# Sampled values weighted head by head on GpSimd behind a one-hot of VectorE

## The chip, the cores and the metric

One core of a Trainium2 chip runs the kernel. The metric is the time of one execution on the device, in microseconds (us), lower is better; runs of the same kernel are told by their median. The engines are TensorE (PE, with its weight loads shown as PEld), VectorE (DVE), ScalarE (ACT), GpSimd (POOL) and SyncE (SP, which issues the DMAs).

## The reference, cut to what matters

Two decoder layers over x of shape (2, 512, 128). What this change touches is the sampled cross attention of the first layer: for each query, head and one of NK = 5 offsets, a place in a context of 77 keys is computed, the two neighbouring values are gathered, and weighted with the interpolation weights and the softmax over the five samples:

```python
sk = 0.5 * (w0 * _gather_pad0(Kh, i0) + w1 * _gather_pad0(Kh, i1))
sv = 0.5 * (w0 * _gather_pad0(Vh, i0) + w1 * _gather_pad0(Vh, i1))
scores = jnp.einsum('bhqd,bhqkd->bhqk', Qh / math.sqrt(HD), sk)
attn = jax.nn.softmax(scores, axis=-1)
ctx = jnp.einsum('bhqk,bhqkd->bhqd', attn, sv)
```

Behind it come the output projection, the residual, a norm and a mixture of experts (a shared one of eight, and two of eight routed ones for each token), then the second layer.

## The kernel before

Tokens lie 128 to a partition tile, NT = 4 tiles for each of B = 2 batches. The gather is done by TensorE: for each of the 32 (batch, head) pairs, called heads n = 0 to 31 here, SP fetches the places of that head, broadcast over partitions, into one of five `oneHot` buffers; VectorE turns them into a one-hot in place (L1040, bf16, 78x2560); TensorE multiplies it with the split keys and values in 60 small matmuls (`gather`, L1568, all recorded at L1417); VectorE multiplies the gathered keys with the query (`dots`, L1049) and reduces them (`sum_dots`, L1054); ScalarE copies the gathered values to `vSam` (L682). `vSam` is a ring of RING = 20 heads.

All engines walk the same loop over n (`for n in range(HEADS)`). VectorE's order within step n is `dots(n-2)`, `one_hot(n)`, `sum_dots(n-2)`, and then the side work that `beside_samples` hangs on n. This side work is cut into numbered steps: `settle(b, k)` for k = 0 to 28 takes batch b from its scores to its routing, and three hand-written tuples say at which n (SETTLE_FIRST for batch 0, SETTLE_HALF for batch 1) or at which slot s of the first batch's experts (SETTLE_AT, the rest of batch 1) each step is issued, by every engine. The steps that matter:

- k = 0, 1, 2 (first eight heads) and 7, 8, 9 (last eight): softmax of the scores; k = 2 and 9 end with writing half of `shares` (L1083).
- k = 3, 4, 10, 11: one quarter (four heads, q = 0 to 3) of `vSam` is multiplied by `shares` on GpSimd (L576, 128x1280).
- k = 5, 6, 12, 13: `sum_values` reduces that quarter on VectorE into `yTok` (L1061) and raises `x_ctxt`.
- k = 14 to 17: transpose, output projection, residual; k = 18 to 21 norm; k = 22 to 27 router. k = 27 on VectorE ends with the slot numbers (L1142, `r_pos`) and the tiles' experts (`r_tiles`).
- k = 28: GpSimd scatters the tokens to their slots in DRAM, eight indirect DMAs (L585).

After the loop every engine goes on to `experts(0, beside_first)`. Its four shared units are a gate and an up matmul on TensorE, a SiLU on ScalarE (unit 0: Tanh), and `hidden_unit` on VectorE (L1212 and L1213 for unit 0, else L1215). VectorE's order there is: slot 0, unit 0, slots 1 and 2, unit 1, slots 3 and 4, unit 2, slots 5 and 6, unit 3, slot 7. The up matmul of unit i waits for the hidden product of unit i - 2 (two PSUM banks, `up_of`, L1662), and the shared output matmuls (`shared_out`) wait for all four. GpSimd runs no slots: after the loop it issues what is left of batch 1's steps in order.

Of the kernel before, what the change touches and what calls it, by code (L numbers as in the profile page):

```python
# [12 lines left out]
ALU = mybir.AluOpType  # L13
# [3 lines left out]
P = 128  # L17
B, S, D = 2, 512, 128
NT = S // P
C = 77  # L20
H, HD = 16, 8
NK = 5
# [11 lines left out]
RING = H + 4  # L34
# [27 lines left out]
def program(nc, d, out):  # L62
    with ExitStack() as ctx:
        def sb(name, shape, dt=F32):
            return ctx.enter_context(nc.sbuf_tensor(name, shape, dt))
# [107 lines left out]
        vSam, at = shared(0, [P, RING, NT, HD * NK * 2])  # L173
# [62 lines left out]
        shares = sb("shares", [P, H * NT, NK, 2])  # L236
# [103 lines left out]
        def tiles_before(nn, i, n):  # L340
# [7 lines left out]
        HEADS, LAG, BUFFERS = B * H, 2, 3  # L348

        PREPARE_AT = (2, 2, 3, 4, 5, 4, 4, 6, 6, 8)  # L350
        SETTLE_FIRST = (9, 9, 10, 10, 10, 12, 13, 17, 17, 18, 18, 18, 20, 21, 22, 22, 23, 25, 25, 26, 27, 27, 28, 29, 29,
                        30, 31, 31, 31)
        SETTLE_HALF = (25, 25, 26, 26, 26, 28, 29)
        SETTLE_AT = (0, 1, 2, 2, 2, 5, 7, 9, 10, 11, 13, 13, 15, 17, 18, 19, 20, 21, 22, 25, 26, 26)
        ROTATIONS = (27, 29, 31, 33, 35, 37, 39, 41, 43)
        READY_AT = (28, 30, 32, 34, 36, 38, 40, 42, 44, 45, 46, 47, 48, 49, 50, 51, 52, 53, 54, 55)

        def beside_samples(n, prepare, settle):

            for k in range(PREPARE):  # L360
                if PREPARE_AT[k] == n:
                    prepare(1, k)
            for k in range(SETTLE):
                if SETTLE_FIRST[k] == n:
                    settle(0, k)
            for k in range(len(SETTLE_HALF)):
                if SETTLE_HALF[k] == n:
                    settle(1, k)

        def beside_experts(s, settle, ready, rotations):  # L370

            for k in range(len(SETTLE_AT)):
                if SETTLE_AT[k] == s:
                    settle(1, len(SETTLE_HALF) + k)
            for k in range(len(ROTATIONS)):
                if ROTATIONS[k] == s:
                    rotations(k)
            for k in range(READY):
                if READY_AT[k] == s:
                    ready(k)  # L380

        def sampled(n):

            a = (4, 6, 0)[n % BUFFERS]
            return psum[:, a:a + 2, :].rearrange("p a (t c) -> p (a t) c", t=2)

        @block.sync
        def _(sp):
# [112 lines left out]
        def _(pool):  # L501
# [13 lines left out]
            def norm(layer, b):  # L515
                rstd_of(ln_moments[b], layer + 1, b, ln_rstd[b])
# [36 lines left out]
            def add_row(stage, b):  # L553

                xb = x[:, b * NT:(b + 1) * NT, :]
                pool.wait_ge(ln_xn[b], (2, 4, 5)[stage])
                if stage == 2:
                    pool.wait_ge(e_weights, 2)
                pool.tensor_tensor(xb, xb, lateRows[:, stage, :].unsqueeze(1).to_broadcast([P, NT, D]),
                                   ALU.add).then_inc(a_based, 1)  # L560
# [4 lines left out]
            add_row(0, 0)  # L565

            def settle(b, k):
                if k in (3, 4, 10, 11):

                    q = (3, 4, 10, 11).index(k)  # L570
                    pool.wait_ge(x_shares, 2 * b + q // 2 + 1)
                    pool.wait_ge(x_vread, b * H + 4 * q + 4)
                    v3 = vSam[:, (b * H + 4 * q) % RING:(b * H + 4 * q) % RING + 4].rearrange(
                        "p h t (e s) -> p (h t) e s", e=HD)
                    w = shares[:, 4 * q * NT:4 * (q + 1) * NT].rearrange("p a k j -> p a (k j)")
                    pool.tensor_tensor(v3, v3, w.unsqueeze(2).to_broadcast([P, 4 * NT, HD, NK * 2]),  # L576
                                       ALU.mult).then_inc(x_shared, 1)
                elif k == 18:
                    norm(2, b)
                elif k == 28:  # L580

                    pool.wait_ge(r_pos, b + 1)
                    pool.wait_ge(r_zero, 16 * B)
                    for i in range(2 * NT):
                        pool.indirect_dma_start(  # L585
                            xD[b], bass.IndirectOffsetOnAxis(ap=slotI[:, b, i:i + 1], axis=0),
                            xn[:, b * NT + i % NT, :], None).then_inc(r_scat, 16)

            def tail(b, k):
# [20 lines left out]
                elif k == 19:  # L610

                    pool.wait_ge(e_kve, 1)
                    if b:
                        pool.wait_ge(e_s, b * H)
                    pool.tensor_tensor(kBlock[:], keT[:, b, :].unsqueeze(1).to_broadcast([P, H, C]),
                                       headMask[:].unsqueeze(2).to_broadcast([P, H, C]), ALU.mult).then_inc(e_kb, 1)

            for n in range(HEADS):
                if n == 2:
                    add_row(0, 1)  # L620
                beside_samples(n, prepare, settle)
            for k in range(len(SETTLE_HALF), SETTLE):
                settle(1, k)
# [8 lines left out]
        def _(act):  # L632
# [44 lines left out]
            def read_values(n):  # L677

                act.wait_ge(x_kread, n + 1)
                if n >= RING:  # L680
                    act.wait_ge(x_ctxt, (n - RING) // 4 + 1)
                act.copy(vSam[:, n % RING].rearrange("p t (e s) -> p t s e", e=HD),  # L682
                         sampled(n)[:, :, NK * 2 * HD:2 * NK * 2 * HD].rearrange(
                             "p t (s e) -> p t s e", e=HD)).then_inc(x_vread, 1)
# [182 lines left out]
        def _(dve):  # L867
            steps = [0]

            def link(ins):  # L870
                steps[0] += 1
                ins.then_inc(dve_step, 1)
                dve.wait_ge(dve_step, steps[0])
# [168 lines left out]
            def dots(n):  # L1042

                b, h = divmod(n, H)
                dve.wait_ge(x_sampled, n + 1)
                dve.wait_ge(x_qtok, b + 1)
                q4 = qTok[:, b, :, HD * h:HD * h + HD].unsqueeze(2).to_broadcast([P, NT, 2 * NK, HD])
                k4 = sampled(n)[:, :, 0:NK * 2 * HD].rearrange("p t (s e) -> p t s e", e=HD)
                dve.tensor_tensor(prod[:], k4, q4, ALU.mult).then_inc(x_kread, 1)  # L1049
# [5 lines left out]

            def sum_values(b, q):

                dve.wait_ge(x_shared, 4 * b + q + 1)
                v = vSam[:, (b * H + 4 * q) % RING:(b * H + 4 * q) % RING + 4]
                o = yTok[:, b, :, 4 * q * HD:4 * (q + 1) * HD].rearrange("p t (h e) -> p h t e", e=HD)  # L1060
                dve.tensor_reduce(o, v.rearrange("p h t (e s) -> p h t e s", e=HD), AX, ALU.add).then_inc(x_ctxt, 1)  # L1061

            def settle(b, k):
# [6 lines left out]
                w = w01[:, b, hs].rearrange("p h t k j -> p (h t k) j")  # L1070
# [7 lines left out]
                elif k in (2, 9):  # L1078
# [4 lines left out]
                    dve.tensor_tensor(shares[:, part].rearrange("p a k j -> p (a k) j"), w,  # L1083
                                      flat[3].rearrange("p a k -> p (a k)").unsqueeze(2).to_broadcast(
                                          [P, NT * NO // 2, 2]), ALU.mult).then_inc(x_shares, 1)
                elif k in (5, 6, 12, 13):
                    sum_values(b, (5, 6, 12, 13).index(k))
                elif k == 17:
                    dve.wait_ge(x_y, b + 1)
# [295 lines left out]
            for n in range(HEADS):  # L1385
                if n >= LAG:
                    dots(n - LAG)
                one_hot(n)
                if n >= LAG:
                    sum_dots(n - LAG)  # L1390
                if n == 0:
                    attended(1)
                elif n == 1:
                    norm_apply(1, 1)
                beside_samples(n, prepare, settle)
# [4 lines left out]
            def beside_first(s):  # L1400
                beside_experts(s, settle, ready, rotations)
# [13 lines left out]
        def _(pe):  # L1415
# [152 lines left out]
            def gather(n):  # L1568

                b, h = divmod(n, H)  # L1570
                if n >= BUFFERS:
                    pe.wait_ge(x_kread, n - BUFFERS + 1)
                    pe.wait_ge(x_vread, n - BUFFERS + 1)
                pe.wait_ge(x_hot, n + 1)
                o = sampled(n)
                for t in range(NT):
                    for kk in range(NK):
                        dst = o[:, t, 0:4 * NK * HD].rearrange("p (v s e) -> p v s e", v=2, s=NK)[:, :, kk, :]
                        at = kk * S + t * P
                        for part in range(3):  # L1580
                            ins = mm(dst, oneHot[0:CP, n % SLOTS, at:at + P], kvS[:, b, part, h], part == 0, part == 2)
                ins.then_inc(x_sampled, 1)
# [402 lines left out]
```

## Time and profile before

| what | us |
|---|---|
| median of 3 runs (484.77 to 488.11) | 486.73 |
| the profiled execution, its time on the device | 488.91 |
| its span in the profile | 487.1 |
| PE busy in the span, share | 348.5, 72% |
| DVE busy, share | 310.5, 64% |
| ACT busy, share | 137.9, 28% |
| POOL busy, share | 100.5, 21% |

The time on the device is the span and what lies around it. Busy shares are means over stages with different limits: the stretch in which the 32 heads are sampled runs from 40.8 us (first one-hot) to 152 us of the span. In a profile row, "idle before <-X" is the time an engine stood still before the instruction and what ended it; PEclk is the granted TensorE clock, 1.00 being 2.4 GHz and 0.50 being 1.2 GHz.

### The profile page before, as it was taken

How to read it: one execution, taken by the hardware profiler on the slowest of the kernel's cores; microseconds unless marked ns; L12 is line 12 of the kernel's file. 1: busy time of each engine (PE TensorE's matmuls, PEld its weight loads, DVE VectorE, ACT ScalarE, POOL GpSimd, SP SyncE). 2: the span in 40 equal slices, each digit the busy share in tenths (PEclk: the TensorE clock that was granted, in tenths of full speed). 3: DMA queues.
4: the chain of work that ended last, by engine and by line, in shares of the span. 5: the costliest groups of instructions: out<-in, count | busy, mean ns of one | idle time of the engine just before them, and what ended most of it. 6: DMA issues, size and time to landing. Idle time of an engine off the chain costs nothing.

```text
span 487.1 us, 9667 instructions
## 1 busy us (share of the span) xinstructions
PE 348.5 (72%) x3875; PEld 282.1 (58%) x3875; DVE 310.5 (64%) x724; ACT 137.9 (28%) x284; POOL 100.5 (21%) x100
## 2 busy tenths in 40 slices
PE   6987994748455778879858999916766265896255
PEld 3666884748353577878458799714436144575134
DVE  5667789999996446974305235417524989385785
ACT  2210132312223124333203423404670121273121
POOL 4433004040505510600322021162010302000100
PEclk9876555555555898989979999977998665599585
DMA  8908343534305824862562576010000000000000
GB/s 236 288 9 231 110 133 113 169 125 134 89 1 170 305 74 162 289 192 87 168 254 79 189 261 217 23 44 0 1 1 0 0 1 7 16 1 1 1 1 22
DMA packets 26346, 51.22 MB, mean 105 GB/s; under 512 B 3403, under 2 KB 18092, under 8 KB 26302
## 3 DMA queue, kind: packets, MB, share of 16 engines
q1 hardware_dynamic: 25278, 48.50, 31.8%
q0 software_dynamic: 1024, 2.10, 1.3%
q8 instruction: 31, 0.51, 0.5%
q14 instruction: 13, 0.11, 0.1%
HBM read 44.92 MB, written 5.67 MB: 104 GB/s over the span
## 4 chain that ended last, share of the span: by engine, by line
PE 41%; DVE 26%; issue 14%; POOL 6%; ACT 6%; DMA 5%; SPq 1%; POOLq 0%; DVEq 0%; ACTq 0%
PE psum L1417 34%; PE psum L1847 2%; PE psum L1832 2%; DMA xSlot<-xD 2%; ACT shared L634 2%; DVE stats L877 2%; POOL xD L585 2%; DVE xn L889 2%; DVE shared L1040 1%; DVE scratch L1049 1%; POOL yGot L597 1%; POOL rstd L513 1%; POOL shared L576 1%; DVE qamax L922 1%; DVE scratch L935 1%
## 5 line engine op out<-in xcount | busy, mean ns | idle before, releaser
L1417 PE MATMUL psum<-shared 78*128 78x32 bf16 (+2 forms) x2142 | 109.2, 208 | 51.1 <-DVE shared L1040 34.8
L1417 PEld LDWEIGHTS psum<-shared 78*128 78x128 bf16 (+1 forms) x2142 | 91.5, 118 | 59.1 <-issue 25.3
L1417 PE MATMUL psum<-xgT,wR 128*128 128x128 f32 x480 | 63.6, 288 | 2.3 <-ACT xgT L634 1.6
L1215 DVE TENSOR_TENSOR hidden<-gSilu,psum 128x512 f32<-128x512 f32 x37 | 25.3, 685 | 60.2 <-PE psum L1417 58.8
L1417 PEld LDWEIGHTS psum<-xgT,wR 128*128 128x128 f32 x480 | 60.7, 204 | 3.1 <-issue 2.1
L1040 DVE TENSOR_SCALAR shared<-shared,loc 78x2560 bf16<-78x2560 bf16 x32 | 40.0, 1251 | 2.1 <-DMA shared<-placesD 2.1
L512 POOL TENSOR_SCALAR varEps<-moments 128x4 f32<-128x4 f32 x14 | 3.8, 271 | 166.0 <-DVE moments L880 166.0
L682 ACT COPY shared<-psum 128x320 f32<-128x320 f32 x32 | 22.7, 736 | 51.3 <-DVE scratch L1049 51.1
L1417 PE MATMUL psum<-wR,hidden 128*128 128x128 f32 x240 | 32.8, 280 | 3.6 <-DVE hidden L1215 2.6
L634 ACT ACTIVATE shared<-psum 128x384 f32<-128x384 f32 (+2 forms) x68 | 24.8, 397 | 34.8 <-PE psum L1870 23.3
L576 POOL TENSOR_TENSOR shared<-shared,shares 128x1280 f32<-128x1280 f32 x8 | 23.2, 2920 | 48.7 <-DVE shares L1083 48.7
L1417 PEld LDWEIGHTS psum<-wR,hidden 128*128 128x128 f32 x240 | 29.5, 193 | 5.1 <-DVE hidden L1215 3.6
L738 ACT ACTIVATE gSilu<-psum 128x512 f32<-128x512 f32 x37 | 22.1, 597 | 33.7 <-PE psum L1417 32.0
L597 POOL DMA_INDIRECT yGot<-yD,slotI x16 | 15.3, 958 | 46.0 <-DMA yD<-ySlot 41.7
L585 POOL DMA_INDIRECT xD<-xn,slotI x16 | 16.6, 1036 | 37.4 <-DVE slotI L1142 33.1
L1832 PE MATMUL psum<-ident,shared 128*128 128x128 f32 x96 | 17.2, 293 | 9.3 <-ACT shared L634 9.2
L1344 DVE TENSOR_REDUCE peak<-psum 128x4 f32<-128x308 f32 x32 | 15.1, 471 | 13.4 <-PE psum L1417 13.3
L807 ACT ACTIVATE shared<-shared 128x308 f32<-128x308 f32 x32 | 14.7, 460 | 28.7 <-DVE shared L1347 27.6
L1832 PEld LDWEIGHTS psum<-ident,shared 128*128 128x128 f32 x96 | 12.3, 149 | 18.0 <-ACT shared L807 10.5
L634 ACT ACTIVATE ySlot<-psum 128x128 f32<-128x128 f32 x30 | 8.3, 275 | 49.6 <-PE psum L1417 49.6
L889 DVE TENSOR_SCALAR xn<-x,moments,rstd 128x128 f32<-128x128 f32 x48 | 17.0, 416 | 7.6 <-POOL rstd L513 7.5
L1417 PE MATMUL psum<-xT,wS 128*128 128x512 f32 x32 | 17.7, 703 | 5.0 <-ACT shared L682 5.0
(241 smaller groups left out, 564.7 us busy)
## 6 DMA issues: line engine op xcount, KB each, us to landing
wR<-in_wE SPq DMA_DIRECT2D x30, 768.0 KB, 4.5
shared<-placesD SPq DMA_DIRECT2D x32, 400.0 KB, 3.9
xD<-ySlot SPq DMA_DIRECT2D x2, 960.0 KB, 9.4
yD<-ySlot SPq DMA_DIRECT2D x30, 64.0 KB, 4.2
xSlot<-xD SPq DMA_DIRECT2D x6, 256.0 KB, 4.4
wS<-in_wS SPq DMA_DIRECT2D x1, 768.0 KB
x<-in_x SPq DMA_DIRECT2D x2, 256.0 KB, 2.9
out<-x SPq DMA_DIRECT2D x8, 64.0 KB, 1.6
```

Source lines behind the costliest of these rows:

```text
L576: pool.tensor_tensor(v3, v3, w.unsqueeze(2).to_broadcast([P, 4 * NT, HD, NK * 2]), ALU.mult).then_inc(x_shared, 1)
L585: pool.indirect_dma_start(xD[b], bass.IndirectOffsetOnAxis(ap=slotI[:, b, i:i + 1], axis=0), xn[:, b * NT + i % NT, :], None).then_inc(r_s ...
L597: pool.indirect_dma_start(yGot[:, i // NT, i % NT, :], None, yD[b], bass.IndirectOffsetOnAxis(ap=slotI[:, b, i:i + 1], axis=0)).then_inc(r ...
L634: return act.activation(dst, src, ACT.Identity, **kw)
L682: act.copy(vSam[:, n % RING].rearrange("p t (e s) -> p t s e", e=HD), sampled(n)[:, :, NK * 2 * HD:2 * NK * 2 * HD].rearrange("p t (s e) - ...
L738: act.activation(gSilu[:, n % 2, :], g, ACT.Silu).then_inc(m_silu, 1)
L889: ins = dve.tensor_scalar(xn[:, b * NT + t, :], x[:, b * NT + t, :], moments[:, b, t, 0:1], rstd[:, b, t:t + 1], ALU.subtract, ALU.mult)
L1040: dve.tensor_scalar(hot, hot, loc[0:CP, 0:1], None, ALU.is_equal).then_inc(x_hot, 1)
L1215: dve.tensor_tensor(h, gSilu[:, n % 2, :], u, ALU.mult).then_inc(m_h, 1)
L1344: link(dve.tensor_reduce(peak[:, n % 2, :], s3, AX, ALU.max))
L1417: return pe.matmul(o, lhsT, rhs, start=start, stop=stop)
L1832: ins = pe.transpose(bank[pb[j % len(pb)]][:, k * P:k * P + P], prob[:, n % 3, k * P:k * P + P], ident[:])
```

## The change

The weighting of the 32 heads is dealt out anew. Batch 0: heads 0 to 7 one by one on GpSimd, head m at step m + 11, each time after `x_hot` says that the one-hot of that step is done; quarters q = 2 and 3 (k = 10, 11) on VectorE. Batch 1: heads 16 to 19 one by one on GpSimd at steps 27 to 30; q = 1 (k = 4) and q = 3 (k = 11) as four-head instructions on GpSimd; q = 2 (k = 10) on VectorE. The steps of batch 0 from k = 12 on are hung one head earlier, `sum_values` of q = 0 and 1 later; of batch 1, k = 4 and 5 move to step 31 and k = 6 to slot 1 of the experts.

```diff
-        SETTLE_FIRST = (9, 9, 10, 10, 10, 12, 13, 17, 17, 18, 18, 18, 20, 21, 22, 22, 23, 25, 25, 26, 27, 27, 28, 29, 29,
-                        30, 31, 31, 31)
-        SETTLE_HALF = (25, 25, 26, 26, 26, 28, 29)
-        SETTLE_AT = (0, 1, 2, 2, 2, 5, 7, 9, 10, 11, 13, 13, 15, 17, 18, 19, 20, 21, 22, 25, 26, 26)
+        SETTLE_FIRST = (9, 9, 10, 10, 10, 15, 19, 17, 17, 18, 18, 19, 19, 20, 21, 21, 22, 24, 24, 25, 26, 26, 27, 28, 28,
+                        29, 30, 30, 31)
+        SETTLE_HALF = (25, 25, 26, 26, 31, 31)
+        SETTLE_AT = (1, 0, 1, 2, 2, 2, 5, 7, 9, 10, 11, 13, 13, 15, 17, 18, 19, 20, 21, 22, 25, 26, 26)
...
+        def weighted_at(n):
+            return n + 11 if n < H // 2 else n + 11 if H <= n < H + 4 else None
+
+        def shared_count(b, q):
+            return {(0, 0): 4, (0, 1): 8, (1, 0): 12, (1, 1): 13, (1, 3): 14}.get((b, q))
...
+        def weighting(n, heads):
+            v3 = vSam[:, n % RING:n % RING + heads].rearrange("p h t (e s) -> p (h t) e s", e=HD)
+            w = shares[:, n % H * NT:(n % H + heads) * NT].rearrange("p a k j -> p a (k j)")
+            return v3, v3, w.unsqueeze(2).to_broadcast([P, heads * NT, HD, NK * 2])
...
             def settle(b, k):
-                if k in (3, 4, 10, 11):
+                if b and k in (4, 11):
                     q = (3, 4, 10, 11).index(k)
+                    if q == 1:
+                        pool.wait_ge(x_hot, HEADS)
                     pool.wait_ge(x_shares, 2 * b + q // 2 + 1)
                     pool.wait_ge(x_vread, b * H + 4 * q + 4)
...
+                    pool.tensor_tensor(*weighting(b * H + 4 * q, 4), ALU.mult).then_inc(x_shared, 1)
...
+            def weigh_head(n, m):
+                pool.wait_ge(x_hot, n + 1)
+                pool.wait_ge(x_shares, 2 * (m // H) + 1)
+                pool.wait_ge(x_vread, m + 1)
+                pool.tensor_tensor(*weighting(m, 1), ALU.mult).then_inc(x_shared, 1)
...
+                for m in range(HEADS):
+                    if weighted_at(m) == n:
+                        weigh_head(n, m)
                 beside_samples(n, prepare, settle)
...
             def sum_values(b, q):
-                dve.wait_ge(x_shared, 4 * b + q + 1)
+                if shared_count(b, q):
+                    dve.wait_ge(x_shared, shared_count(b, q))
...
+                elif k == 10 or (b == 0 and k == 11):
+                    dve.wait_ge(x_shares, 2 * b + 2)
+                    dve.wait_ge(x_vread, b * H + 4 * (k - 8) + 4)
+                    link(dve.tensor_tensor(*weighting(b * H + 4 * (k - 8), 4), ALU.mult))
```

## Rows read from the trace of the kernel before

**Rows 1.** The page's costliest groups: busy, mean ns, idle before and its releaser.
```profile
L1417 PE MATMUL psum<-shared 78*128 78x32 bf16 (+2 forms) x2142 | 109.2, 208 | 51.1 <-DVE shared L1040 34.8
L1040 DVE TENSOR_SCALAR shared<-shared,loc 78x2560 bf16<-78x2560 bf16 x32 | 40.0, 1251 | 2.1 <-DMA shared<-placesD 2.1
```
**Rows 2.** Busy time by stretch: PE, PEld, DVE, ACT, POOL, then PEclk, DMA share, GB/s.
```profile
84.00:145.00 61.00, 37.19 (x1128) 35.61 (x1124) 58.38 (x106) 15.31 (x24) 13.34 (x6) 0.50 0.36 104
```
**Rows 3.** Timeline of DVE (start, duration, instruction): end of step 10, steps 11, 12, 14, 15.
```profile
75.53 0.49 DVE L1083 TENSOR_TENSOR shares<-shared,scratch 128x320 f32<-128x320 f32 x1
...
76.34 3.13 DVE L1040 TENSOR_SCALAR shared<-shared,loc 78x2560 bf16<-78x2560 bf16 x1
...
80.32 2.41 DVE L1040 TENSOR_SCALAR shared<-shared,loc 78x2560 bf16<-78x2560 bf16 x1
...
88.06 0.88 DVE L1040 TENSOR_SCALAR shared<-shared,loc 78x2560 bf16<-78x2560 bf16 x1
...
89.77 0.87 DVE L1040 TENSOR_SCALAR shared<-shared,loc 78x2560 bf16<-78x2560 bf16 x1
```
**Rows 4.** POOL's pair at 76.10, and each of its two instructions (min/median/max ns).
```profile
76.10 5.94 POOL L576 TENSOR_TENSOR shared<-shared,shares 128x1280 f32<-128x1280 f32 x2 [27.12 <-DVE shares L1083]
```
```profile
L576 POOL TENSOR_TENSOR shared<-shared,shares x2: 2694/2990/3287, 76.1 to 78.8; 128x1280 f32<-128x1280 f32 x2
```
**Rows 5.** Timeline of PE in bare steps.
```profile
89.08 5.96 PE L1417 MATMUL psum<-shared 78*128 78x32 bf16 x205 [1.34 <-DVE shared L1040]
```
**Rows 6.** Timeline: DVE instructions beside one POOL instruction, at two places.
```profile
47.71 1.26 POOL L559 TENSOR_TENSOR x<-x,lateRows 128x512 f32<-128x512 f32 x1 [0.93 <-DVE xn L889]
48.08 1.58 DVE L1040 TENSOR_SCALAR shared<-shared,loc 78x2560 bf16<-78x2560 bf16 x1
...
410.69 1.42 POOL L559 TENSOR_TENSOR x<-x,lateRows 128x512 f32<-128x512 f32 x1 [7.69 <-DVE xn L889]
411.02 1.47 DVE L935 SCALAR_TENSOR_TENSOR scratch<-shared 128x352 f32<-128x352 f32 x1
412.53 0.53 DVE L937 TENSOR_TENSOR scratch<-scratch 128x352 f32<-128x352 f32 x1
```
**Rows 7.** Timeline of DVE: a product of two operands in SBUF, 1120 elements.
```profile
217.82 1.32 DVE L939 TENSOR_TENSOR scratch<-scratch 128x1120 f32<-128x1120 f32 x1
```
**Rows 8.** Timeline at the end of the sampling: DVE, then POOL's scatter and last pair.
```profile
144.53 0.87 DVE L1040 TENSOR_SCALAR shared<-shared,loc 78x2560 bf16<-78x2560 bf16 x1
...
147.62 0.17 DVE L1129 TENSOR_SCALAR tiles<-psum 128x8 f32<-128x8 f32 x1 [1.82 <-PE psum L1417]
...
150.10 0.49 DVE L1049 TENSOR_TENSOR scratch<-psum,shared 128x320 f32<-128x320 f32 x1
```
```profile
149.81 1.24 POOL L585 DMA_INDIRECT xD<-xn,slotI  x1 [17.38 <-DVE slotI L1142]
...
160.14 5.36 POOL L576 TENSOR_TENSOR shared<-shared,shares 128x1280 f32<-128x1280 f32 x2
```
**Rows 9.** Timeline of the shared units of the first experts: PE, then DVE.
```profile
152.52 9.91 PE L1417 MATMUL psum<-xT,wS 128*128 128x512 f32 x16 [5.02 <-ACT shared L682]
165.02 3.65 PE L1417 MATMUL psum<-wS,hidden 128*128 128x128 f32 x16 [2.59 <-DVE hidden L1215]
```
```profile
157.71 0.31 DVE L1080 TENSOR_REDUCE scratch<-scratch 128x32 f32<-128x160 f32 x1
...
159.21 0.68 DVE L1215 TENSOR_TENSOR hidden<-gSilu,psum 128x512 f32<-128x512 f32 x1
...
162.89 1.49 DVE L1061 TENSOR_REDUCE yTok<-shared 128x128 f32<-128x1280 f32 x1 [1.38 <-POOL shared L576]
164.29 0.68 DVE L1215 TENSOR_TENSOR hidden<-gSilu,psum 128x512 f32<-128x512 f32 x1
```
**Rows 10.** Busy time by stretch, columns as in rows 2: TensorE's clock rises, and is low again.
```profile
158.00:158.50 0.50, 0.50 (x2) 0.21 (x2) 0.43 (x3) 0.48 (x1) 0.50 (x1) 0.83 0.74 246
...
166.00:168.00 2.00, 2.00 (x12) 2.00 (x11) 1.02 (x1) 0.00 (x0) 0.00 (x0) 0.50 1.02 287
```

More of the change, by code:

```diff
@@ L567, in settle @@
             def settle(b, k):
-                if k in (3, 4, 10, 11):
+                if b and k in (4, 11):
                     q = (3, 4, 10, 11).index(k)
+                    if q == 1:
+                        pool.wait_ge(x_hot, HEADS)
                     pool.wait_ge(x_shares, 2 * b + q // 2 + 1)
                     pool.wait_ge(x_vread, b * H + 4 * q + 4)
[L573 to L577, printed above, removed]
+                    pool.tensor_tensor(*weighting(b * H + 4 * q, 4), ALU.mult).then_inc(x_shared, 1)
                 elif k == 18:
```

## The prediction

> **What bounds the kernel now.** I read the page's costliest groups first, then the table by stretch, the timelines of VectorE, GpSimd and TensorE, and last the stretches of the clock. TensorE's largest group, the gather matmuls, stood idle 51.1 us, 34.8 of it until a one-hot of VectorE was done [rows 1]. The table of busy time by stretch says what that means: from 84 to 145 us VectorE was busy 58.38 of 61 us and TensorE 37.19 [rows 2]. So the sampling stage is bound by VectorE, and what one instruction there gives or takes moves the end. The one-hots have a mean of 1251 ns, and VectorE's timeline shows why: a lone one takes 0.87 us, but those of steps 11 and 12 took 3.13 and 2.41 [rows 1, 3]. GpSimd's pair of weightings lay beside them. Its first instruction ran 76.10 to 78.79; the one-hot began at 76.34 and ended at 79.47, 0.68 behind it. The second ended at 82.08 and the second one-hot at 82.73, 0.65 behind; this weighting itself took 3.29 where the first took 2.69 [rows 3, 4]. One weighting and one one-hot exclude each other. A single GpSimd addition does the same: it ended at 48.97, the one-hot at 49.66, 0.69 behind [rows 6]. `sum_dots` and `dots`, a reduce and a product with one operand in PSUM, keep their 0.48 and 0.49 there.
>
> **The gap that the change aims at.** In a bare step the next one-hot starts 1.71 after the last (88.06, 89.77), so 0.84 behind its end, and would end 1.71 behind that end [rows 3]. A GpSimd instruction started 0.08 behind the end (as the first pair behind L1083: 75.53 + 0.49, then 76.10 [rows 3, 4]) and d long ends at 0.08 + d, and the one-hot at 0.08 + d + 0.68 at the earliest. There is no delay up to d = 0.95. TensorE takes 5.96 x 60 / 205 = 1.74 us a head in bare steps [rows 5], about VectorE's 1.71, and keeps up.
>
> **The cost of each part, on VectorE's chain.**
>
> 1. Three pairs of blocked one-hots go (76.10 is one; the other two have the same 5.94 us). Each pair costs 3.13 + 2.41 - 2 x 0.87 = 3.80 [rows 3]. Gain 11.4.
> 2. k = 10 and 11 of batch 0 now are VectorE products of 1280 elements with both operands in SBUF. The trace has none; one of 1120 took 1.32 [rows 7], and the reduce over 1280 elements took 1.49 [rows 9]. I take 1.49, and 0.04 for the linked wait: 2 x 1.53 = 3.1 lost. Bounds 2 x 1.36 and 2 x 1.8.
> 3. `sum_values(1, 1)` leaves the sampling for slot 1: start to start 1.4 (162.89 to 164.29 [rows 9]). Gain 1.4 here, taken up below.
> 4. Twelve head weightings of 320 elements. 512 elements took 1.26 [rows 6] and 1280 took 2.69 [rows 4]: 1.86 ns an element and 0.31 fixed, so d = 0.91. A quarter of the whole instruction, 0.67, is the lower bound, the 512-element 1.26 the upper. At 0.91 the one-hots behind bare steps (11 to 14, 16, 27) lose nothing; at 1.26 six of them lose 0.31 each, 1.9 in all. At steps 17, 18 and 29, softmax or router products with both operands in SBUF meet the head instead. Such an instruction was held too: 352 elements took 1.47 beside a GpSimd addition and 0.53 after it [rows 6]. I put 0.45 at step 17 and 0.25 for 18 and 29: 0.7 lost, bounds 0 and 2.6.
>
> Sum: 11.4 - 3.1 + 1.4 - 0.7 = 9.0 us earlier at the end of the sampling. The steps hung one head earlier change the order and not the sum: each wait (under 1 us around the first residual, and the 1.82 before L1129 [rows 8]) keeps its producer at the same distance.
>
> Weighed against this, the Trainium skill, GPSIMD Engine Reference, section 4.1 Engine selection, wants an elementwise product on VectorE. By it the three quarters that go head by head would cost 3 x 1.53 = 4.6 of the bound engine instead of my 0.7; the trace has both prices for 1280 elements near enough (2.69 and about 1.49), and the rule holds only where GpSimd's time isn't free. Its section 3.1 gives about 2.6 cycles an element; as an estimate that is 0.69 us for 320, before dispatch, and the sum would be some tenths better than mine.
>
> **What is given back in the experts.** Let E be the start of the first gate matmul (152.52 before [rows 9]). Before, the one-hot of step 31 came first and k = 27 behind it. Now k = 27 lies in step 30 and the one-hot of 31 behind it. Measured from the end of one-hot 30: r_cnt wait 2.22, k = 27 2.48 (147.62 to 150.10 [rows 8]), dots and one-hot 31 1.27 from start to end, sum_dots and `sum_values(1, 0)` about 1.8, the last dots and sums 1.5, and the ACT copy to E 0.9: together 10.2. GpSimd starts its scatter 4.41 behind that end (149.81 less 144.53 + 0.87 before [rows 8]), needs 10.33 for the eight DMAs (149.81 to 160.14), and only then comes the four-head k = 4, 2.7: done at 17.45, which is E + 7.25.
>
> VectorE comes to k = 6 (`sum_values(1, 1)`) at slot 1 at E + 5.2 (157.71 [rows 9]) and waits 2.1 for it. Queued behind are the reduce 1.4, k = 9 with 1.6 and k = 10 with 1.53. k = 9's two products meet GpSimd's k = 11, which runs from E + 7.3 to E + 10.0: 0.5 more, as in [rows 6]. Hidden unit 1 ends near E + 13.0 instead of E + 7.4 (it started at 159.21 [rows 9]). The up matmul of unit 3 waits for it: TensorE has done all else by E + 8.9 and idles 4. The clock had fallen to 0.50 after the 2.59 us of idleness before 165.02 [rows 9, 10], so I take that matmul at its slow 1.7 (eight such matmuls took the 9.91 us at a clock that rose after 5.5 [rows 9, 10]: 1.7 each before, 0.86 behind). Then hidden unit 3 starts at E + 15.1 and the shared output at E + 15.9; before it was E + 12.5 (165.02). Lost 3.4. With no meeting of k = 9 and a fast matmul it is 2.5; with the clock low 3 us longer than before, 5.
>
> From there on TensorE's order rules as before. The scatter is done earlier relative to its reader, the expert weights too, and `sum_values(1, 3)` is ready before its transposes, so the rest moves as a whole.
>
> **Sum.** 9.0 - 3.4 = 5.6 us. The profiled execution, span 487.1 and time 488.91, would become 481.5 and 483.3. It stood 2.2 above the median, so the median goes from 486.73 to 481.1.
>
> **The rivals.**
>
> - A. The head instructions outlast the gap (d near 1.26): 1.9 more, gain 3.7, 483. For it speaks that no row has so small a weighting, against it that this fit would need a fixed 0.67 at 320 elements, where 512 leave 0.31 [rows 4, 6].
> - B. The stall in the experts costs more, because TensorE's clock stays low through the shared output: gain about 3, 483.7. The clock rose 5.5 us behind the first start, and behind the second, at 165.02, it was still at 0.50 up to 168 [rows 9, 10]; a start behind a longer idle time can do worse.
> - C. The stall costs little, since what is ahead of hidden unit 3 was waiting before already (1.38 and 2.59 us [rows 9]): gain 7 to 9, 478.5. Against it: four pieces now queue ahead of unit 1, not of unit 3.
> - D. Slower: each head instruction has a fixed cost so large that it holds the one-hot behind it nearly like a four-head one. With d at 2.7 six bare one-hots lose 1.75 each and four other steps about 1.1: 15 lost, 496. It decides from about d = 1.6 on, where the 5.6 are gone; 512 elements in 1.26 [rows 6] speak against it.
> - E. The change does not do what it says: the wait on `x_hot` is met late, the instruction slides into the next one-hot, and the blocking stays, spread thin: 487. The 0.08 us from L1083 to GpSimd [rows 3, 4] speaks against it.
>
> **How the numbers follow.** Forecast 0.48 (479.5 to 482.7), A 0.17, B 0.12, C 0.16, D 0.03, E 0.04. From C down to A and B up, and the bounds of the terms, the range is 477.5 to 484.5. A measurement of this kernel tells about 1% (4.9 us) from no change, so faster begins at 481.9: C and seven tenths of the forecast, 0.50. Within 1%: A, B, E and the rest of the forecast, 0.47. Slower: 0.03.
>
> **What would show it.** Right: one-hots of 0.87 us from step 11 on, mean below 0.95; GpSimd's heads at 0.9; E near 143.5; VectorE waiting 2 us for GpSimd at slot 1; TensorE idle about 4 us before the up matmul of unit 3. Wrong: one-hots of 1 to 1.2 (A), shared output matmuls slow for over 4 us (B), no idle TensorE there (C). The forecast fails above all if the sampling turns out bound by something that the blocked one-hots covered, as TensorE's 1.74 a head or the DMA of the places, which would show as waits before `dots` or the one-hots.

## The result, and the profile after

Over 20 runs each, the changed kernel has a median of 484.71 us (480.80 to 487.71) and the kernel before 487.11 (484.08 to 490.88); the ratio is 0.9942 with a 95% interval of 0.9918 to 0.9966. Here and below the ratio comes, with its interval, from the comparison of the runs and is not the quotient of the two medians, which lie 2.4 us apart. It stands for 2.8 us gained (1.7 to 4.0), half of the 5.6 forecast; the median lies just outside the forecast's range. The profiled execution has a span of 485.9 us and a time of 487.71.

The costliest groups of the page after, against [rows 1]:

```profile
L1444 PE MATMUL psum<-shared 78*128 78x32 bf16 (+2 forms) x2142 | 109.1, 207 | 46.5 <-DVE shared L1062 29.9
L1062 DVE TENSOR_SCALAR shared<-shared,loc 78x2560 bf16<-78x2560 bf16 x32 | 28.6, 895 | 2.0 <-DMA shared<-placesD 2.0
L635 POOL TENSOR_TENSOR shared<-shared,shares 128x320 f32<-128x320 f32 x12 | 9.7, 812 | 53.7 <-DVE shared L1062 53.7
```

The one-hots (now L1062) take 28.6 us in all where they took 40.0: 11.4 less, to the tenth what the first term said. But TensorE's wait for them fell by less than 5. A head weighting lasts 0.81 us.

VectorE's timeline at step 11 against [rows 3] (step 12 has 0.87 too), then a product that the change put on it (L1112), and the places where it lost something that it did not lose before:

```profile
78.55 0.87 DVE L1062 TENSOR_SCALAR shared<-shared,loc 78x2560 bf16<-78x2560 bf16 x1
...
91.64 0.81 DVE L1096 TENSOR_TENSOR scratch<-scratch,shared 128x320 f32<-128x320 f32 x1
...
96.77 1.49 DVE L1112 TENSOR_TENSOR shared<-shared,shares 128x1280 f32<-128x1280 f32 x1
...
119.31 1.12 DVE L911 TENSOR_SCALAR xn<-x,moments,rstd 128x128 f32<-128x128 f32 x4 [0.61 <-POOL rstd L527]
...
130.16 0.19 DVE L1127 TENSOR_REDUCE rstat<-psum 128x4 f32<-128x32 f32 x1 [1.63 <-PE psum L1444]
```

The softmax product of step 17 (L1096) is held to 0.81 by a head weighting, as forecast. The norm waits 0.61 for GpSimd, and the router 1.63 for TensorE's logits, where it waited 0.24 before. That row of the kernel before:

```profile
136.85 0.19 DVE L1100 TENSOR_REDUCE rstat<-psum 128x4 f32<-128x32 f32 x1 [0.24 <-PE psum L1417]
```

GpSimd's side, from the timeline: the reciprocal root of the norm, the first DMA of the scatter, and the two four-head weightings behind it:

```profile
117.53 1.66 POOL L527 TENSOR_TENSOR rstd<-varEps,minusHalf 128x4 f32<-128x4 f32 x1
...
141.75 1.69 POOL L597 DMA_INDIRECT xD<-xn,slotI  x1 [3.54 <-DVE slotI L1169]
...
152.35 2.72 POOL L589 TENSOR_TENSOR shared<-shared,shares 128x1280 f32<-128x1280 f32 x1
158.17 4.01 POOL L589 TENSOR_TENSOR shared<-shared,shares 128x1280 f32<-128x1280 f32 x1 [3.10 <-DVE shares L1106]
```

And the shared units, VectorE and TensorE, against [rows 9]:

```profile
155.10 1.49 DVE L1084 TENSOR_REDUCE yTok<-shared 128x128 f32<-128x1280 f32 x1 [2.29 <-POOL shared L589]
...
158.12 1.49 DVE L1112 TENSOR_TENSOR shared<-shared,shares 128x1280 f32<-128x1280 f32 x1
159.65 1.28 DVE L1242 TENSOR_TENSOR hidden<-gSilu,psum 128x512 f32<-128x512 f32 x2
```
```profile
160.39 2.07 PE L1444 MATMUL psum<-xT,wS 128*128 128x512 f32 x2 [3.66 <-DVE hidden L1242]
163.31 3.78 PE L1444 MATMUL psum<-wS,hidden 128*128 128x128 f32 x16 [0.85 <-DVE hidden L1242]
```

The first gate matmul started at 147.55. This is the stall of the forecast: VectorE waits 2.29 us for the weighting behind the scatter, hidden unit 1 starts at 159.65, TensorE idles 3.66 us and starts the shared output at 163.31.

**How to compare.** The first 70 us of two executions differ, also where the kernels are the same up to there: this one reached the one-hot of step 10 at 75.34, the one before at 73.13, and over all profiles of the table below it lies between 71.19 and 75.80. So spans of single profiles say little here, and I measure from the one-hot of step 10: to E (first gate matmul of the experts), from E to S (first shared output matmul), and from S to R (VectorE's sum of the shared output with x, at 170.94 before and 169.43 after). Differences of starts of timeline rows, in us; the last column is the span less R:

```
kernel                    10 to E   E to S   S to R    sum    to before   ratio (95%)                 R to end
before                      79.39    12.50     5.92   97.81                                            316.2
changed                     72.21    15.76     6.12   94.09     -3.72     0.9942 (0.9918 to 0.9966)    316.5
e12_changed_again           72.14    15.77     7.23   95.14     -2.67     0.9941 (0.9910 to 0.9972)    314.0
e1_reduce_late              72.17    13.11     5.91   91.19     -6.62     0.9855 (0.9803 to 0.9907)    316.2
e2_no_hot_wait              73.77    15.77     7.16   96.70     -1.11     0.9961 (0.9928 to 0.9994)    313.6
e3_router_later             71.46    17.00     6.84   95.30     -2.51     0.9932 (0.9896 to 0.9968)    313.8
e4_before_no_weighting      68.83    12.50     5.65   86.98    -10.83     0.9781 (0.9730 to 0.9831)    319.4
e5_filled_and_late          72.31    11.69     5.27   89.27     -8.54     0.9864 (0.9822 to 0.9905)    316.0
e6_no_products              69.21    15.74     6.98   91.93     -5.88     0.9875 (0.9837 to 0.9913)    313.4
e7_fill_only                72.40    13.05     5.76   91.21     -6.60     0.9895 (0.9844 to 0.9945)    319.0
e8_two_heads                73.44    15.77     6.46   95.67     -2.14     0.9916 (0.9884 to 0.9948)    313.3
e9_stall_filled             72.17    15.42     5.70   93.29     -4.52     0.9898 (0.9838 to 0.9957)    315.7
e10_best_filled             72.41    11.68     5.28   89.37     -8.44     0.9870 (0.9825 to 0.9916)    316.5
e11_before_filled           79.41    12.41     4.54   96.36     -1.45     0.9973 (0.9941 to 1.0005)    315.1
```

The sum's difference and the ratio tell the same in every row within about 2 us. The last column isn't the same everywhere: it runs from 313.3 to 319.4 us, and it moves with the granted clock behind R, which is taken up at the end of the experiments. The comparison up to S doesn't depend on it.

### The profile page after: what moved, and what is told of

Its sections match the earlier page's. It is cut to its first block, busy times and chain, and to the rows that moved or that the text cites. A ratio compares the mean times of both kernels' runs of the same rounds, so it can differ in the third digit from the quotient of the medians.

```text
span 485.9 us, 9683 instructions
## 1 busy us (share of the span) xinstructions
PE 353.2 (73%) x3875; PEld 284.1 (58%) x3875; DVE 305.6 (63%) x727; ACT 138.0 (28%) x284; POOL 94.0 (19%) x106
## 4 chain that ended last, share of the span: by engine, by line
PE 33%; DVE 24%; ACT 6%; issue 5%; POOL 4%; DMA 3%; SPq 1%; POOLq 0%; DVEq 0%; ACTq 0%
PE psum L1444 27%; PE psum L1859 2%; DMA xSlot<-xD 2%; PE psum L1874 2%; ACT shared L656 2%; POOL yGot L609 1%; DVE xn L911 1%; DVE scratch L957 1%; DVE stats L899 1%; DVE scratch L959 1%; DVE shared L950 1%; DVE hidden L1242 1%; DVE qamax L944 1%; DVE x L1258 1%; DVE shared L963 1%
## 5 line engine op out<-in xcount | busy, mean ns | idle before, releaser
L1062 DVE TENSOR_SCALAR shared<-shared,loc 78x2560 bf16<-78x2560 bf16 x32 | 28.6, 895 | 2.0 <-DMA shared<-placesD 2.0
L1444 PE MATMUL psum<-xT,wS 128*128 128x512 f32 x32 | 19.0, 741 | 6.0 <-DVE hidden L1242 3.7
L635 POOL TENSOR_TENSOR shared<-shared,shares 128x320 f32<-128x320 f32 x12 | 9.7, 812 | 53.7 <-DVE shared L1062 53.7
```

The source lines that it names most:

```text
L1062: dve.tensor_scalar(hot, hot, loc[0:CP, 0:1], None, ALU.is_equal).then_inc(x_hot, 1)
L1444: return pe.matmul(o, lhsT, rhs, start=start, stop=stop)
```

## The experiments

The theory after the first profile: the sampling won 7.2 us instead of 9.0, since waits came out from under the blocked one-hots; the experts gave back 3.3 to S, and possibly more behind it by a low clock. The edits are to the changed kernel unless said otherwise; the diffs show the lines that matter.

**The stall at slot 1.** The reduce k = 6 moves from slot 1 to slot 7.

```diff
-        SETTLE_AT = (1, 0, 1, 2, 2, 2, 5, 7, 9,
+        SETTLE_AT = (7, 0, 1, 2, 2, 2, 5, 7, 9,
```

> The changed kernel with one step moved: sum_values(1, 1), k = 6, goes from slot 1 to slot 7 of the experts. Theory (the missing time is split: about 1.8 us less won in the sampling than predicted, because waits came out from under the blocked one-hots, and 3.3 us given back because VectorE waits at slot 1 for GpSimd's k = 4 behind the scatter): the wait of 2.29 us and the reduce of 1.4 leave the way of hidden unit 1. k = 9's two products then meet GpSimd's k = 4 and lose up to 1.5, so hidden unit 1 starts about 2 us earlier than in the changed kernel (E + 10 instead of E + 12.1, E being the start of the first gate matmul) and the shared output matmuls start near E + 13.8 instead of E + 15.8. Time about 2 us under the changed kernel, ratio to before 0.990. Rival (the slot 1 wait is no cost, since TensorE has slack there): ratio stays 0.994 and the shared output stays at E + 15.8.

E to S fell from 15.76 to 13.11 us and the ratio to 0.9855, more than expected. The theory holds: the stall is dear, one moved reduce takes 2.65 us of it, and the interval (0.9803 to 0.9907) lies clear of that of the changed kernel. The meeting that was foreseen is there too. GpSimd's k = 4 ran from 149.86 to 152.58, and VectorE's timeline has:

```profile
150.60 2.17 DVE L1105 TENSOR_TENSOR scratch<-scratch 128x160 f32<-128x160 f32 x1
```

A softmax product that takes 0.33 takes 2.17 us until GpSimd's k = 4 has ended.

**The wait on x_hot.**

```diff
             def weigh_head(n, m):
-                pool.wait_ge(x_hot, n + 1)
...
-                    if q == 1:
-                        pool.wait_ge(x_hot, HEADS)
```

> The changed kernel without the waits of GpSimd on x_hot: each head weighting starts as soon as its shares and values are there, so heads 0 to 7 run in one burst behind step 10 and heads 16 to 19 in another behind step 26. Theory (one-hot and weighting exclude each other, and the wait puts the weighting into the gap): three or four one-hots of the first burst and two of the second meet a weighting and are held up to 0.8 us each; about 2 to 2.5 us slower than the changed kernel, ratio 0.998 to 0.999, one-hots with a maximum of 1.3 to 1.7 us. Rival (what helps is only that the instructions are short, the order is worth nothing): held one-hots lose under 0.1 us each, ratio 0.994.

GpSimd did eight heads in one burst, and the one-hots beside it were held. From the timelines of GpSimd and VectorE:

```profile
77.44 8.55 POOL L632 TENSOR_TENSOR shared<-shared,shares 128x320 f32<-128x320 f32 x8 [27.13 <-DVE shares L1103]
```
```profile
79.77 1.29 DVE L1059 TENSOR_SCALAR shared<-shared,loc 78x2560 bf16<-78x2560 bf16 x1
```

Six one-hots took 1.25 to 1.30 us, 0.4 more each and about 2.4 in all; E came only 1.56 later than in the changed kernel, since the logits wait shrank from 1.63 to 1.21 and the softmax product of step 17 met no head any more. So the order has a worth, about 1.5 us in the profile; in the ratios (0.9961 against 0.9942) the intervals overlap, and it isn't shown there. Most of the 11.4 us comes from the instruction being short, not from the wait in front of it.

**The gap.** Six weightings of two heads instead of twelve of one. The counts that `sum_values` waits for are halved with them, and each weighting waits for the values of two heads.

```diff
-            return n + 11 if n < H // 2 else n + 11 if H <= n < H + 4 else None
+            return n + 12 if n % 2 == 0 and (n < H // 2 or H <= n < H + 4) else None
...
-                pool.tensor_tensor(*weighting(m, 1), ALU.mult).then_inc(x_shared, 1)
+                pool.tensor_tensor(*weighting(m, 2), ALU.mult).then_inc(x_shared, 1)
```

> The changed kernel with the twelve head weightings joined to six of two heads (640 elements), at steps 12, 14, 16, 18, 28 and 30. Theory (one-hot and weighting exclude each other; a weighting may last up to 0.95 us behind a one-hot at no cost): an instruction lasts about 1.44 us (from 0.81 for 320 and 2.70 for 1280), and the one-hots of steps 13, 15 and 17 last 0.87 + 0.49 = 1.36 us, those of 29 and 31 stay at 0.87; E about 1.3 us later than in the changed kernel, ratio 0.997. Rival (they only slow each other a little while both run): held one-hots under 1.1 us, ratio 0.994.

```profile
81.91 1.45 POOL L635 TENSOR_TENSOR shared<-shared,shares 128x640 f32<-128x640 f32 x1 [2.47 <-DVE shared L1062]
```
```profile
82.67 1.37 DVE L1062 TENSOR_SCALAR shared<-shared,loc 78x2560 bf16<-78x2560 bf16 x1
```

The weighting lasted 1.45 and ended at 83.36, the one-hot at 84.04, 0.68 behind: the rule of the gap to the hundredth. The three held one-hots took 1.27, 1.37 and 1.37; E came 1.23 later. The ratio, 0.9916, isn't above that of the changed kernel; its interval reaches to 0.9948. The profile carries this, the times don't.

**The router's wait.** Steps k = 23 to 27 of batch 0 one head later.

```diff
-        ... 24, 24, 25, 26, 26, 27, 28, 28, 29, 30, 30, 31)
+        ... 24, 24, 25, 26, 26, 27, 29, 29, 30, 31, 31, 31)
```

> The changed kernel with the router steps of batch 0 (k = 23 to 27) one head later, as before. Theory: VectorE's wait of 1.63 us for the router logits in step 28 shrinks to about 0.2, so E comes 1.4 us earlier; but the one-hot of step 31 is again ahead of k = 27, the scatter starts only 2.7 us ahead of E instead of 5.8, so GpSimd's k = 4 is done near E + 10.3 and VectorE waits about 5 us at slot 1. Net 1 to 2 us slower than the changed kernel, ratio 0.997. Rival (the wait for the logits is what ate the gain, and the experts do not care): 1.4 us faster, ratio 0.991.

Half a miss. The wait did not shrink to 0.2: it became 0.99 us ahead of a `dots`, and E came only 0.75 earlier. TensorE's timeline has the transposes and the logits between the gathers there, nearly without idle time, so it seems to be full for these two steps. The experts did as foreseen: VectorE waited 3.53 us at slot 1, E to S rose to 17.00. The sum is worse by 0.2 to 1.2 than in the two profiles of the changed kernel, the ratio (0.9932) the same. Moving the wait about wins nothing; it must be filled.

**The ceiling.** To the kernel before: the six weightings in the sampling cut to a sixteenth.

```diff
+                    nn = 4 * NT if b and q > 1 else 1
+                    v3, w = v3[:, 0:nn], w[:, 0:nn]
```

> The kernel before with six of its eight GpSimd weightings (those inside the sampling) cut to one sixteenth of their elements; 15 of 16 tile-heads of these quarters stay unweighted, so this is the work left out. It measures the ceiling of the change: all six one-hots free and nothing put on VectorE. Theory: one-hots of 0.87 us throughout, 11.4 us less on VectorE's chain, less some 1.4 to 2 us of waits for the router that the blocked one-hots of steps 27 and 28 had covered; the experts as before, since the pair behind the scatter is untouched. Gain 9.5 to 10 us, ratio 0.980. Rival (the sampling is bound by TensorE's 1.74 us a head or by the places' DMA as soon as one-hots are free): gain 5 us or less, ratio above 0.989, with waits before dots or one-hots in most steps.

As expected: 10.56 us to E, ratio 0.9781. With nothing added to VectorE, 11.4 less 0.8 for the logits wait (1.06 instead of 0.24) is what free one-hots are worth. Neither TensorE's pace nor the places' DMA took over: bare steps stay at 1.71 us. The logits wait of this kernel, which keeps the old order of steps:

```profile
128.41 0.19 DVE L1102 TENSOR_REDUCE rstat<-psum 128x4 f32<-128x32 f32 x1 [1.06 <-PE psum L1419]
```

The norm's wait for GpSimd does not appear in it at all. So the freed one-hots account for 0.8 of the 1.4 us by which the logits wait grew in the changed kernel, and for none of the 0.61.

**VectorE's products.**

```diff
-                    link(dve.tensor_tensor(*weighting(b * H + 4 * (k - 8), 4), ALU.mult))
+                    if b:
+                        link(dve.tensor_tensor(*weighting(b * H + 4 * (k - 8), 4), ALU.mult))
```

> The changed kernel without VectorE's two products of batch 0 (k = 10 and 11); its heads 8 to 15 stay unweighted, which is the work left out. Theory (VectorE bounds steps 18 to 20, two products of 1.49 us and their linked waits): E 3.06 us earlier against the one-hot of step 10, 0.9942 becomes 0.988. Rival (TensorE or the places' DMA would take over there): under 2 us.

E came 3.00 us earlier (3.06 expected): these two are paid in full.

**The fill alone.** Batch 1's k = 4 as a VectorE product in step 27; GpSimd's is taken out, and the counts follow.

```diff
-        SETTLE_HALF = (25, 25, 26, 26, 31, 31)
+        SETTLE_HALF = (25, 25, 26, 26, 27, 31)
...
+                elif b and k == 4:
+                    dve.wait_ge(x_shares, 3)
+                    dve.wait_ge(x_vread, H + 8)
+                    link(dve.tensor_tensor(*weighting(H + 4, 4), ALU.mult))
```

> The changed kernel with one part alone: batch 1's k = 4 as a VectorE product in step 27 instead of on GpSimd behind the scatter; k = 6 stays at slot 1. Theory: the wait of 1.63 us for the logits takes the 1.53 us of the product and up to 0.4 us of a meeting with the head weighting of that step, so E comes 0 to 0.5 us later than in the changed kernel; the wait of 2.29 us at slot 1 is gone, hidden unit 1 starts near E + 9.8, the shared output near E + 13.5. About 2 us under the changed kernel, ratio 0.990. Rival: the product costs its full 1.5 us (E later by 1.5), ratio 0.993.

The product took 1.82 us there, held a little by the head weighting of that step, and E came 0.19 later: it lay where VectorE had waited, and was free. E to S was 13.05, as expected (13.5). This shows that the 1.63 is idle time of VectorE and not only a label.

**Both together.**

```diff
-        SETTLE_AT = (1, 0, 1, 2, 2, 2, 5, 7, 9,
+        SETTLE_AT = (0, 0, 1, 2, 5, 2, 7, 7, 9,
```

on top of the edit above.

> The changed kernel with both costs taken out as the theory has them: batch 1's k = 4 becomes a VectorE product in step 27, where VectorE otherwise waits 1.63 us one step later for the router logits; its reduce (k = 6) goes to slot 0, where VectorE waits 2.6 us for unit 0; the reduce k = 12 and the product k = 10 go behind units 1 and 2 (k = 10 to slot 5, k = 12 to slot 7). Theory: E comes 0 to 0.5 us later than in the changed kernel, hidden unit 1 starts near E + 7, the shared output near E + 12, TensorE idle under 2 us before it. Shared output about 7 us earlier against the one-hot of step 10 than before; ratio 0.985, best of all so far by a little. Rival (TensorE is at its own limit around the router steps, so nothing put on VectorE there is free): E comes 1.5 us or more later than in the changed kernel, ratio 0.988 or more.

E + 0.10, E to S 11.69, ratio 0.9864; the sum is 4.8 us under that of the changed kernel's first profile. It is not told apart from e1 by the times.

**The clock.** The granted clock behind S, by stretch from S to R (columns as in [rows 2]): the kernel before, the changed one, and the same once more.

```profile
165.02:170.94 5.92, 5.92 (x38) 5.92 (x39) 1.49 (x2) 0.60 (x1) 0.48 (x1) 0.71 0.76 224
```
```profile
163.31:169.43 6.12, 6.12 (x38) 6.12 (x39) 1.35 (x1) 0.60 (x1) 0.00 (x0) 0.69 0.00 1
```
```profile
163.71:170.94 7.23, 7.23 (x38) 7.23 (x39) 1.34 (x1) 0.60 (x1) 0.00 (x0) 0.58 0.00 1
```

The same 38 matmuls in all three, TensorE busy throughout, and 5.92, 6.12 and 7.23 us. To test that the idle time ahead does this, I gave TensorE four matmuls without use in the stall:

```diff
                     beside(2 * c)
+                    if b == 0 and c == 3:
+                        for _ in range(4):
+                            mm(bank[3], wS[:, 0:P], xT[:, 0, :])
                     mm(up_of(b, c), wS[:, F + c * P:F + c * P + P], xT[:, b, :]).then_inc(m_u, 1)
```

> The changed kernel itself, once more and beside the others. By the theory its stall leaves the clock at 0.50 for longer than the 3.3 us of the kernel before, so that the loss in the experts is 3.3 us to the start of the shared output and 0.2 to 1.2 more behind it: from the first gate matmul to the sum with the residual 21.9 to 23 us, where it was 18.4 before; ratio 0.994. Rival: the clock behind the stall is as short as before, and the ratio is nearer 0.992.

From E to R it is 23.00 us, at the upper end of what was expected, and the ratio is 0.9941.

> The changed kernel with four gate-sized matmuls more (512 columns, their result in a free PSUM bank that nobody reads) ahead of the up matmul of unit 3, where TensorE otherwise idles 3.7 us behind VectorE. Nothing else moves: VectorE's and GpSimd's work and all waits are those of the changed kernel. Theory (part of what the stall costs is the clock that falls in it, which keeps the shared output slow for 3 to 6 us behind it): the granted clock stays at 1.00, the up matmul takes 0.87 instead of 1.7 us, the shared output starts about E + 15.2, and from there to the sum with the residual it is 5.3 us instead of 6.1 to 7.2. Together 1.5 to 2 us under the changed kernel, ratio 0.991. Rival (the clock is set by something else than this idle time): ratio 0.994, clock 0.50 around the shared output as in the changed kernel.

Filled, the up matmul took 1.12 instead of 2.07 us in its rows, S to R 5.70. S came only 0.34 us earlier, at E + 15.42 and not the E + 15.2 of the expectation. The expected clock of 1.00 behind S did not come either: it still fell to 0.50 for some 3 us from S on, behind a last 1.46 us of idleness, as in the kernel before; what went was the longer low stretch. The ratio is 0.9898 with an interval that overlaps the changed kernel's, and the medians of the two, run beside each other, are 484.64 and 484.80; so the times don't show a gain. The idle time right before S doesn't tell by itself what the clock does: e5 idled 2.33 us there and its clock stayed at 1.00, with nothing filled in. The control is the kernel before with three such matmuls ahead of the shared output:

```diff
+                    if b == 0 and t == 0:
+                        for _ in range(3):
+                            mm(bank[3], wS[:, 0:P], xT[:, 0, :])
                     shared_out(b, t)
```

> The kernel before with three such matmuls ahead of the shared output, where TensorE idled 2.59 us and the clock stood at 0.50 for 3.3 us afterwards. Theory of the clock: 1.00 throughout, the shared output and what follows 0.6 us or more faster, but the third matmul may come 0.2 us in the way; ratio 0.998 to 0.999. Rival: no change in the clock behind 165 us, ratio 1.000 or above.

```profile
163.01:167.55 4.54, 4.53 (x38) 4.34 (x39) 1.49 (x1) 0.60 (x1) 0.48 (x1) 1.00 0.79 219
```

1.00 throughout and 4.54 us where it was 5.92; the ratio, 0.9973 (0.9941 to 1.0005), agrees with the 1.4 us and doesn't prove it. Two such matmuls in e5's kernel:

> The kernel of e5_filled_and_late with two such matmuls ahead of the shared output, where TensorE idles 2.33 us. Its clock stayed at 1.00 in the profile anyway, so by the theory the time is that of e5, ratio 0.986; it gains over it only if in other executions the clock falls there. Rival (the matmuls come in the way of the shared output): 0.5 us slower.

0.9870 against 0.9864: no difference, as expected, where the clock stood at 1.00 anyway.

**Behind R.** What a low clock costs up to R is not simply added to the end. The stretch from R + 20 to R + 48 us, in the kernel before and in the changed kernel's second profile:

```profile
190.94:218.94 28.00, 23.70 (x185) 23.12 (x186) 23.62 (x49) 8.40 (x19) 8.41 (x8) 0.88 0.74 241
```
```profile
190.94:218.94 28.00, 22.32 (x198) 21.55 (x199) 25.48 (x52) 9.00 (x20) 8.15 (x8) 1.00 0.76 252
```

The kernel before has 0.88, and so has the changed kernel's first profile: the clock falls twice there. In the second profile and in e2, e3 and e6, the four with 6.8 to 7.2 us from S to R, it stays at 1.00, and from R to the end they take 313.4 to 314.0 us instead of 316.2 (e8, with 6.46 us from S to R, has 0.94 and 313.3). From the one-hot of step 10 to the end, the changed kernel is 3.4 us under the kernel before in its first profile and 4.9 in its second, although the second lost more between S and R. So these profiles show no loss by the clock that lasts to the end. What ties the two stretches together is open.

## Why the prediction was right and wrong

**The sampling, forecast 9.0, measured 7.2.** The first three terms of the sum were right: one-hots 11.4 (page: 40.0 to 28.6), products 3.1 (e6: 3.0), reduce 1.4. The fourth, 0.7 for head weightings in the way, came to 0.3 (at L1096); d was 0.81 and not 0.91. Two gaps ahead of `dots`, 0.10 and 0.04, are not theirs by what the rows show: the first of these `dots` starts 2.09 us behind the start of its gather (79.57, 81.66), and it does the same in e8 (76.36, 78.45), where the first weighting comes a step later. The step that failed is the sentence that the shifted steps change the order and not the sum, since each wait keeps its producer at the same distance. The distance in steps stayed; the distance in time did not. Before, the blocked one-hots of steps 27 and 28 (3.13 and 2.41 us) and the 1.49 us of `sum_values(1, 0)` (at 133.55) lay beside TensorE's transposes and logits and ahead of their reader, and covered them. With them gone the logits came 1.63 us late instead of 0.24: 1.4 lost. e4, with the old order, shows 0.8 of it as the one-hots' part. The other 0.6 is put down to the reduce, which moved to step 31; no run tests that by itself, but e7 shows that a product in the same stretch takes the wait up, so that it is idle time. The norm's 0.61 comes from the new order and not from the one-hots, since e4 doesn't have it: batch 1's first softmax products (120.53 to 122.05 before) stood between the norm's moments and their reader and now stand behind it, and GpSimd's reciprocal root, which ran under them, took 1.66 us beside a one-hot instead of 1.09. 11.4 - 3.1 + 1.4 - 0.3 - 0.1 - 1.4 - 0.6 = 7.3, and 7.18 were measured. The prediction did say that it would fail if the blocked one-hots had covered something; it looked for TensorE's pace and the places' DMA, and it was the router and the norm.

**The experts to S, forecast 3.4, measured 3.26.** Right in place and size: the weighting behind the scatter ended at E + 7.5 (7.25 forecast), unit 1 started at E + 12.1 (about 12.4), S lay at E + 15.76 (15.9). e1, e7 and e5 show the cause. One piece of it was wrong and hidden by another: I let GpSimd's k = 11 start at E + 7.3, but it needs the shares of k = 9 and started at 158.17, E + 10.6. So it did not meet k = 9 but k = 10, which was first, and it was GpSimd that was held (4.01 us), off the path. Most of the 0.5 us that this did not cost were spent by the scatter (10.60 instead of 10.33, its first DMA 1.69 instead of 1.24) and by the matmul that took 2.07 instead of 1.7. That the sum came out so close is partly luck.

**Behind S, forecast nothing, measured 0.2 and 1.3 up to R.** "From there on the rest moves as a whole" left out what rival B had named: the clock stays low for longer. The five kernels that carry the whole stall unfilled (changed, e2, e3, e6, e8) and e12 have 6.1 to 7.2 us from S to R, mean 6.8, against 5.92 before (5.65 in e4, which has the same stall as the kernel before) and 5.3 to 5.9 where the stall is shortened (e1, e5, e7). That is 0.9 us more on the mean up to R; by the section on what is behind R it isn't shown that it is lost at the end.

Together: 9.0 - 3.4 = 5.6 was forecast. Up to S, 3.9 us are what the profiles give (3.92 and 4.0 in the two of the changed kernel), and 2.8 (1.7 to 4.0) was measured. So 1.8 of the missing 2.8 us are waits that lost their cover. The other 1.1 lie behind S or in the spread of the times, whose interval reaches to 4.0; the clock is the candidate and isn't shown to be the cause.

**The rivals.** A did not happen (d was shorter). B's figure, a gain of about 3, lies nearest to the 2.8 measured, but by luck: two thirds of what was missing was lost in the sampling, of which B says nothing. C did not happen: four pieces ahead of unit 1 cost what they were said to. D and E fell with the first timeline: heads of 0.81 us, one-hots of 0.87. The sign was right; a gain over 1% was given 0.50, and it was 0.6%.

Weighed against the Trainium skill, GPSIMD Engine Reference: section 4.1 would have kept the head products on VectorE. e6 gives their price there, 1.5 us for four heads, and the changed kernel about 0.3 us for twelve on GpSimd, so here the measurement decides against the rule. Section 3.1 led to an estimate of 0.69 us before dispatch for a head; it was 0.81.

**A better version.** e1, one number in a tuple, has 0.9855, and e5 0.9864; both beat both kernels. By the profiles e5 is 1.9 us ahead of e1, by the times the two are the same.

## What to carry to other kernels

When a stretch on the bounding engine gets shorter, look for what it had covered on the others: for each wait that the shortened stretch crosses, take the producer's own chain in microseconds and not in steps. The same holds for a reordering: ask of each piece that moves what ran under it. Before moving a piece behind a long one on another engine's queue, work out when it ends against the slot where it is read; here one reduce at slot 1 instead of slot 7 gave back, by the times, more than the change kept (0.9942 against 0.9855). And an idle stretch ahead of dense matmuls can cost itself and then a slow clock behind it (5.92 us against 4.54 for the same 38 matmuls, e11); but follow that second price to the end of the kernel before counting it: the changed kernel's second profile paid more of it than the first and was done sooner, counted from the one-hot of step 10.

## What was not expected of the hardware

A GpSimd product with two operands in SBUF and a VectorE product of that kind exclude each other as one-hots do, in either direction: 0.33 us became 2.17 on VectorE (e1), 2.7 became 4.01 on GpSimd. Short ones cost little: against instructions of 0.81 us, back to back, a one-hot lost 0.4 us (e2). The reciprocal root of four elements, 1.04 us in most places, took 1.66 beside a one-hot. And behind the same stall TensorE's granted clock came back at different times: 0.69 and 0.58 on the mean from S to R, and 6.12 and 7.23 us, in two profiles of the same kernel. The one with the longer low stretch then kept 1.00 from R + 20 to R + 48, where the other fell twice. What decides between them stays open.
